# Macaron block with a routed feed-forward: the first unit sorted on TensorE, combination by halves, a shorter attention timetable, scatters ahead of gathers, half of the second bias on VectorE

## What was changed

Routing now transposes the raw rows and multiplies them with a centred router matrix, so that the transposes need not wait for the normalised rows; the standard deviation comes in afterwards. For the first unit, the eight home tiles no longer go through device memory: VectorE builds a one-hot matrix for each expert, TensorE multiplies the rows by it, and ScalarE copies the product into `xT`; its seven overflow tiles are still scattered and loaded. The first bias goes in by one extra matmul into each fold's bank. From the second unit on the home tiles' second bias is added by VectorE in the copy that empties the bank, and TensorE's bias matmul is left out there. The combination waits for half of a gather at a time. The timetable is drawn together: the first unit's tiles begin at tick 10 instead of 30, attention takes 23 ticks instead of 29 and begins 21 ticks after a unit's last up product instead of 24, and layer-2 scatters stand ahead of the gathers of layer 1 that they followed. Ticks go from 308 to 284.

```diff
-    ROUTE_CLOSE = dict(stats=0, var=1, root=2, scale=3, norm=4, hi=6, turn=6, xT=7, lo=7, logits=8, copy=9)
-    PICK_CLOSE = dict(choose=0, count=3, place=4, slots=5, names=6, scatter=6)
+    ROUTE_CLOSE = dict(stats=0, turn=0, var=1, xT=1, root=2, scale=2, logits=2, norm=3, copy=4, hi=5, lo=6)
+    PICK_CLOSE = dict(choose=0, count=1, place=2, slots=3, scatter=4, names=6)
...
+    EARLY = 6
+    ATT = dict(first=0, second=1, stats=2, var=3, norm=4, bias=6, turn=7, xT=8, kv=9, v=10, query=9, q=10, qq=11,
+               kk=12, kxv=14, inverse=15, sums=17, weight=18, project=20, out=21)
...
-    ROUTE_LEN, PICK_LEN, ATT_LEN = 13, 6, 29
+    ROUTE_LEN, PICK_LEN, ATT_LEN = 6, 5, 23
...
-    route0 = {0: 0, 1: 16, 2: 25, 3: 49}
-    pick = {0: 10, 1: 26, 2: 38, 3: 65}
...
-    begin = {0: 30}
+    route0 = {0: 0, 1: 11, 2: 21, 3: 39}
+    pick = {0: 5, 1: 15, 2: 27, 3: 45}
...
+    begin = {0: 10}
+
+    sort_at = {j: begin[0] + 2 * j - (3 if j else 2) for j in range(E)}
+    LOAD0 = 19
...
-                att[b] = max(begin[u] + 2 * tiles[u] + 4 + GAP + 14 * n, att[b - 1] + 14 if b else 0)
+                att[b] = max(begin[u] + 2 * tiles[u] + 5 + HALVES + 14 * n, att[b - 1] + 14 if b else 0)
...
+            if u == 0:
+                return [(E, E + 2), (E + 2, E + 4), (E + 4, tiles[0])]
...
+            def sorted_in(j):
+                act.wait_ge(u_sort, j + 1)
+                s.activation(xT[0][:, :, j * P:(j + 1) * P], ps_b[:, 0:2 * P].rearrange("p (h n) -> p h n", h=2), ACT.Copy).then_inc(u_in, 1)
...
+            def sort_places():
+
+                pre = ps_c[:, 64:64 + TB * E].rearrange("p (t e) -> p t e", e=E)
+                v.scalar_tensor_tensor(out=local[:, :, :], in0=pre, scalar=1.0, in1=mask16[:, 0:TB, :], op0=ALU.add, op1=ALU.mult).then_inc(u_pos, 1)
+
+            def sort_rows(j):
+                dve.wait_ge(u_pos, 1)
+                if j >= 2:
+                    dve.wait_ge(u_sort, j - 1)
+                v.tensor_tensor(sort_s[:, j % 2, :, :], iota1[:, :].unsqueeze(1).to_broadcast((P, TB, P)),
+                                local[:, :, j:j + 1].to_broadcast((P, TB, P)), ALU.is_equal).then_inc(u_pick, 1)
...
-                v.tensor_copy(y_sb[u % 2][:, j, :], down_ps[q % 2][:, 0:D]).then_inc(e_y, 1)
+                if u == 1 and j == 0:
+                    dve.wait_ge(b2_rows, 16)
+                if u and j < E:
+                    v.scalar_tensor_tensor(out=y_sb[u % 2][:, j, :], in0=b2_all[:, j * D:(j + 1) * D], scalar=W1_SCALE,
+                                           in1=down_ps[q % 2][:, 0:D], op0=ALU.mult, op1=ALU.add).then_inc(e_y, 1)
+                else:
+                    v.tensor_copy(y_sb[u % 2][:, j, :], down_ps[q % 2][:, 0:D]).then_inc(e_y, 1)
...
-                if h == 0:
-                    dve.wait_ge(c_got[b], 16 * 2 * TB * (l + 1))
+
+                dve.wait_ge(c_got[b], 16 * (2 * TB * l + TB * (h + 1)))
...
+                for h in range(2):
+                    for b in att_due(n, "first", (h - 1) * EARLY):
+                        combine_first(0, b, h)
+                    for b in att_due(n, "second", (h - 1) * EARLY):
+                        combine_second(0, b, h)
...
-                pe.wait_ge(r_xn, i + 1)
+                if l:
+                    pe.wait_ge(a_res, b + 1)
+                else:
+                    pe.wait_ge(x_in[b], 16)
...
-                    r = nc.tensor.transpose(ps_a[:, t * P:(t + 1) * P], xn[:, i % 2, t, :], ident[:, :])
+                    r = nc.tensor.transpose(ps_a[:, t * P:(t + 1) * P], res[:, b * TB + t, :], ident[:, :])
...
-                mm(fold_ps[k][:, :], centre[:, :], w1_raw[:, es, c * P:(c + 1) * P], start=True, stop=True).then_inc(w1_fold, 1)
+                mm(fold_ps[k][:, :], centre[:, :], w1_raw[:, es, c * P:(c + 1) * P], start=True, stop=False)
+                mm(fold_ps[k][:, :], top[:, k, :], b1_s[:, :], start=False, stop=True).then_inc(w1_fold, 1)
+
+            def sort_unit(j):
+                if j == 0:
+                    pe.wait_ge(r_lo, 1)
+                else:
+                    pe.wait_ge(u_in, j)
+                pe.wait_ge(u_pick, j + 1)
+                for h in range(2):
+                    for t in range(TB):
+                        r = mm(ps_b[:, h * P:(h + 1) * P], x_s[:, t, h, :], sort_s[:, j % 2, t, :], start=(t == 0), stop=(t == TB - 1))
+                r.then_inc(u_sort, 1)
...
+                if u == 0 and j < E:
+                    pe.wait_ge(u_in, j + 1)
...
+                if u and j < E:
+
+                    r.then_inc(e_down, 1)
+                    return
```

More of the change, by code:

```diff
@@ L51, in macaron @@
     units_in = [sum(l == k for l, _ in UNITS) for k in range(LAYERS)]
-    ROUTE_CLOSE = dict(stats=0, var=1, root=2, scale=3, norm=4, hi=6, turn=6, xT=7, lo=7, logits=8, copy=9)
-    ROUTE_WIDE = dict(stats=0, var=1, root=1, scale=3, norm=3, hi=5, turn=8, xT=9, lo=8, logits=11, copy=12)
-    PICK_CLOSE = dict(choose=0, count=3, place=4, slots=5, names=6, scatter=6)
[L58 to L62, removed]
+    ROUTE_CLOSE = dict(stats=0, turn=0, var=1, xT=1, root=2, scale=2, logits=2, norm=3, copy=4, hi=5, lo=6)
+    ROUTE_WIDE = dict(stats=0, turn=1, var=1, root=1, xT=2, scale=3, norm=3, logits=4, copy=5, hi=5, lo=7)
+    PICK_CLOSE = dict(choose=0, count=1, place=2, slots=3, scatter=4, names=6)
+    PICK_WIDE = dict(choose=0, count=2, place=3, slots=4, names=7, scatter=5)
+    EARLY = 6
+    ATT = dict(first=0, second=1, stats=2, var=3, norm=4, bias=6, turn=7, xT=8, kv=9, v=10, query=9, q=10, qq=11,
+               kk=12, kxv=14, inverse=15, sums=17, weight=18, project=20, out=21)
     CLOSE = 2
-    ROUTE_LEN, PICK_LEN, ATT_LEN = 13, 6, 29
+    ROUTE_LEN, PICK_LEN, ATT_LEN = 6, 5, 23
     ARRIVE = 22
-    route0 = {0: 0, 1: 16, 2: 25, 3: 49}
-    pick = {0: 10, 1: 26, 2: 38, 3: 65}
-    fold_at = {(0, 0): 9, (0, 1): 9, (0, 2): 14, (0, 3): 14, (1, 0): 15, (1, 1): 15, (1, 2): 16, (1, 3): 23}
-    up_hi_at = {(0, 0): 11, (0, 1): 12, (0, 2): 13, (0, 3): 14, (1, 0): 15, (1, 1): 16, (1, 2): 17, (1, 3): 24}
-    up_lo_at = {(0, 0): 17, (0, 1): 17, (0, 2): 18, (0, 3): 18, (1, 0): 21, (1, 1): 21, (1, 2): 22, (1, 3): 24}
-    begin = {0: 30}
+    route0 = {0: 0, 1: 11, 2: 21, 3: 39}
+    pick = {0: 5, 1: 15, 2: 27, 3: 45}
+    fold_at = {(0, 0): 4, (0, 1): 7, (0, 2): 7, (0, 3): 7, (1, 0): 8, (1, 1): 10, (1, 2): 11, (1, 3): 12}
+    up_hi_at = {(0, 0): 6, (0, 1): 7, (0, 2): 7, (0, 3): 8, (1, 0): 9, (1, 1): 11, (1, 2): 12, (1, 3): 13}
+    up_lo_at = {(0, 0): 9, (0, 1): 9, (0, 2): 9, (0, 3): 9, (1, 0): 10, (1, 1): 12, (1, 2): 13, (1, 3): 14}
+    begin = {0: 10}
+    sort_at = {j: begin[0] + 2 * j - (3 if j else 2) for j in range(E)}
+    LOAD0 = 19
     for u in range(1, U):
@@ L75, in macaron @@
     GAP = 20
+    HALVES = 16
     att = {}
@@ L161, in macaron @@
         pick2 = sb("pick2", [P, P], F16)
+        iota1 = sb("iota1", [P, P])
+        top = sb("top", [64, 2 * CH, P], F16)
+        local = sb("local", [P, TB, E])
+        sort_s = sb("sort_s", [P, 2, TB, P], F16)
         w1_raw = sb("w1_raw", [P, E, FF])
@@ L174, in macaron @@
         b2_raw = sb("b2_raw", [64, E * D])
+        b2_all = sb("b2_all", [P, E * D])
         b2_s = sb("b2_s", [P, E * D], F16)
         nought = sb("nought", [P, 2 * D], F16)
-        b1_raw = sb("b1_raw", [CH, E * P])
-        b1_s = [sb(f"b1_s{h}", [CH, E * P], F16) for h in range(2)]
+        b1_raw = sb("b1_raw", [64, HALF * P])
+        b1_s = sb("b1_s", [64, HALF * P], F16)
         R4 = LAYERS * BATCH * TB
@@ L252, in macaron @@
         b1_lo = sem("b1_lo")
-        b1_row = [sem(f"b1_row{g}") for g in range(2)]
+        u_pos = sem("u_pos")
+        u_pick = sem("u_pick")
+        u_sort = sem("u_sort")
+        u_in = sem("u_in")
         consts = sem("consts")
@@ L272, in macaron @@
         r_xT = sem("r_xT")
+        r_raw = sem("r_raw")
         r_lg = sem("r_lg")
@@ L344, in load_x, with load_b1 @@
                 sp.dma_start(res[:, b * TB:(b + 1) * TB, :], x_v[b]).then_inc(x_in[b], 16)
[L346 to L353, removed]
+            def load_b1(part, g):
+                r = 32 * part + g * CH
+                sp.dma_start(b1_raw[r:r + CH, :].rearrange("c (e n) -> c e n", e=HALF),
+                             b1[g * HALF:(g + 1) * HALF].rearrange("e (c n) -> c e n", c=CH)).then_inc(b1_in, 16)
             def load_down(g):
@@ L365, in _ @@
             load_x(0)
-            sp.dma_start(wr[:, :], w_router).then_inc(wr_in, 16)
-            sp.dma_start(wr_top[:, :], w_router[0:1, :].to_broadcast((P, E))).then_inc(wr_in, 16)
+            sp.wait_ge(bias_room, 1)
+            for part in range(2):
+                for g in range(2):
+                    load_b1(part, g)
             sp.dma_start(b_r[:, :], row(b_router).to_broadcast((P, E))).then_inc(br_in, 16)
-            sp.dma_start(b1_raw[:, :].rearrange("c (e n) -> c e n", e=E), b1.rearrange("e (c n) -> c e n", c=CH)).then_inc(b1_in, 16)
-            sp.wait_ge(consts, 4)
```

(122 more changed lines are left out.)

92 lines of the change are left out of this document (50 added, 42 removed).

## What the kernel has to compute

```python
def ffn(x, W_router, b_router, W1, b1, W2, b2):           # 8 experts, top 2, D = 128, FF = 512
    flat_x = x.reshape(-1, D)                             # 4 x 512 tokens
    logits = flat_x @ W_router + b_router
    top_vals, top_idx = jax.lax.top_k(logits, 2)
    router_weights = softmax(top 2 of the logits, the others -inf)
    for e in range(8):
        h = relu(flat_x @ W1[e] + b1[e])
        y = h @ W2[e] + b2[e]
        final_output = final_output + y * (router_weights[:, e] * expert_mask)[:, None]

def attn(x, Wqkv, bqkv, Wout, bout):
    q, k, v = split(x @ Wqkv + bqkv)
    q, k = q / norm(q), k / norm(k)
    return (q * sum over tokens (k * v)) @ Wout + bout

x = x + 0.5 * ffn(layernorm(x))
x = x + attn(layernorm(x))
x = x + 0.5 * ffn(layernorm(x))
```

## The kernel as it stood

| | before |
|---|---|
| median of 3 runs | 304.06 us (303.5 to 304.6) |
| the profiled execution | 301.94 us, span 300.1 us, mean granted clock 0.935 |
| TensorE matmul busy | 254.0 us (85%) |
| VectorE, ScalarE, GpSimd busy | 124.5, 129.5, 131.2 us |
| first unit's first tile on TensorE | 34.2 us from the start |
| TensorE's waits | 14.6 us for normalised rows, 6.1 us for sorted tiles, 2.8 us for the choice |

### Its profile

One profiled execution on the slowest core, in us unless ns is written; L12 is line 12 of the kernel. 1 busy time (PEld: TensorE's weight loads), 2 busy tenths in 40 slices (PEclk: granted clock), 3 DMA queues, 4 the chain that ended last, 5 costly groups with the idle time before them and its releaser, 6 DMA issues. The chain is left out here.

```text
span 300.1 us, 8111 instructions
## 1 busy us (share of the span) xinstructions
PE 254.0 (85%) x2824; PEld 241.9 (81%) x2824; DVE 124.5 (41%) x584; ACT 129.5 (43%) x280; POOL 131.2 (44%) x160
## 2 busy tenths in 40 slices
PE   0765599999999999999959999699999999999000
PEld 0423599999999999999958999689999999999000
DVE  2386835335171238441952347232525323114320
ACT  3554433635365637463635438254363533333000
POOL 8146156435555550245613655005653563554450
PEclk9996599999999999999997999899999999999755
DMA  7997612952492277122254212712192229533230
GB/s 208 339 305 256 132 56 81 141 136 67 94 185 81 55 93 149 36 73 55 80 105 108 79 55 64 166 29 73 57 215 64 73 73 156 167 84 108 79 79 9
DMA packets 64303, 33.49 MB, mean 112 GB/s; under 512 B 35943, under 2 KB 60296, under 8 KB 64266
## 3 DMA queue, kind: packets, MB, share of 16 engines
q1 hardware_dynamic: 59114, 22.48, 34.3%
q0 software_dynamic: 4096, 8.40, 10.0%
q10 hardware_dynamic: 1056, 2.10, 2.2%
HBM read 10.00 MB, written 15.07 MB: 84 GB/s over the span
## 5 line engine op out<-in xcount | busy, mean ns | idle before, releaser
L1055 PE MATMUL bank<-w_s,h_s 128*128 128x128 f32 (+1 forms) x960 | 133.5, 283 | 0.0
L570 ACT ACTIVATE h_s<-bank 128x512 f32<-128x512 f32 x120 | 71.4, 595 | 109.1 <-PE bank L1037 107.6
L1055 PEld LDWEIGHTS bank<-w_s,h_s 128*128 128x128 f32 x960 | 117.9, 193 | 0.4
L479 POOL DMA_INDIRECT x_rows<-x_s,slot_i x64 | 63.1, 985 | 80.3 <-issue 34.9
L493 POOL DMA_INDIRECT back<-y_rows,slot_i x64 | 60.8, 950 | 78.1 <-DMA y_rows<-y_sb 35.1
L1035 PE MATMUL bank<-xT,w_s 128*128 128x128 f16 x480 | 88.9, 222 | 6.1 <-DMA xT<-x_rows 6.1
L1036 PE MATMUL bank<-xT,w_s 128*128 128x128 f16 x480 | 88.9, 223 | 0.0
L1037 PE MATMUL bank<-xT,w_s 128*128 128x128 f16 x480 | 88.9, 222 | 0.0
L806 DVE COPY y_sb<-bank 128x128 f32<-128x128 f32 x120 | 34.8, 290 | 119.5 <-PE bank L1057 119.1
L1035 PEld LDWEIGHTS bank<-xT,w_s 128*128 128x128 f16 (+1 forms) x480 | 48.2, 100 | 8.8 <-DMA xT<-x_rows 5.8
L1036 PEld LDWEIGHTS bank<-xT,w_s 128*128 128x128 f16 (+1 forms) x480 | 47.8, 100 | 1.4 <-issue 1.3
(11 more groups left out here) (108 smaller groups left out, 206.1 us busy)
## 6 DMA issues: line engine op xcount, KB each, us to landing
y_rows<-y_sb SPq DMA_DIRECT2D x56, 128.0 KB, 2.0
w_raw<-in_L_ffn_W ACTq DMA_DIRECT2D x2, 1024.0 KB, 8.2
w_s<-in_L_ffn_W SPq DMA_DIRECT2D x8, 256.0 KB, 5.3
x_rows<-nought SPq DMA_DIRECT2D x2, 960.0 KB, 9.2
res<-in_L_attn_x SPq DMA_DIRECT2D x4, 256.0 KB, 4.4
x_rows<-x_s,slot_i POOLq DMA_INDIRECT x64, 2.3
back<-y_rows,slot_i POOLq DMA_INDIRECT x64, 2.5
out<-res SPq DMA_DIRECT2D x3, 256.0 KB, 2.1
```

Source lines behind the costliest of these rows:

```text
L479: g.indirect_dma_start(x_rows[u % ROOMS], bass.IndirectOffsetOnAxis(ap=slot_i[:, l, c, t:t + 1], axis=0), x_s[:, t, :, :].rearrange("p h d ...
L570: s.activation(h_s[:, q % 3, :], up_ps[q % 3][:, :], ACT.Relu).then_inc(e_hi, 1)
L1055: mm(o[:, 0:D], h_s[:, q % 3, c * P:(c + 1) * P], w2_s[c][:, bass.ds(e, D)], start=(c == 0), stop=False, skip_group_check=True)
```

## On the chip

Run time went down by 2.8%.

| | before | after |
|---|---|---|
| median (10 runs each, on the same chips) | 302.79 us | 294.29 us |
| ratio, 95% interval | | 0.9715 (0.9676 to 0.9754) |
| span of the profiled execution | 300.1 us | 292.9 us |
| first unit's first tile on TensorE | 34.21 us | 22.57 us |
| TensorE's last matmul ends | 278.35 us | 271.20 us |

What follows compares the result with a forecast made beforehand. The prediction took TensorE to bound the kernel, at 254 of 300 us busy. Its terms, 9 + 5 + 2 - 2.3 - 1 = 12.7 us gained, gave 291 us, range 283 to 299 (faster 0.89, same 0.04, slower 0.07).

Steps and rivals of the forecast that it cites:

- the idle time at the start: TensorE's idle time before its first matmul and in 20 to 34.2 us: some 9 us left instead of 18, a gain of 9.
- the clock: Behind the idle gaps the clock was 0.88 and 0.95, about 4 us lost; 2 us counted as coming back.
- the waits of the layer-2 units: Waits for sorted tiles, 3.0 and 2.6 us in two stretches behind 150 us, should go: a gain of 5 us.
- the added work and waiting: TensorE's matmuls together 2.3 us dearer, and perhaps 1 us of new VectorE and ScalarE waits in the first unit.
- TensorE bounds the kernel: TensorE is busy 254 of 300 us, nearly without a gap from the first tile; its idle time and work count.
- the first tile was put 17 us earlier: The first unit's first tile comes 17 us earlier, not all of it gained: second folds and next routing move in between.
- the strongest way to a slower kernel: VectorE stands at a delayed gather; TensorE stalls some 3 us in five units and the first: about 306 us; slower 0.07.
- The reason given: In that slower case, a scatter now ahead of a gather delays the gather, so VectorE stands and empties no banks.
- Sorting was sized well: On TensorE, 64 sorting matmuls were to cost 3.8 us.
- The second bias: On TensorE, 56 bias matmuls left out were to give 3.4 us.
- The first bias: On TensorE, eight bias matmuls of four times the columns were to cost 1.9 us.
- The 0.06 us for the step of a 128-column matmul: On TensorE, a 128-column matmul was taken to step at 0.06 us.

## Afterwards

### Why the prediction was right in its sign and size, and where its steps missed

The main cause of the 8.5 us gain is that the first unit's eight home tiles are sorted on TensorE and no longer go through device memory, so that its products begin at 22.6 us instead of 34.2 and TensorE's idle time ahead of them is 6.4 us instead of 18.7. With the sort undone, the start's timetable put back near that of before and the transposes of raw rows kept, the first tile came at 35.2 us, the idle time ahead of it was 14.5 us, and the kernel took 303.7 us, 1.0047 (1.0002 to 1.0093) of before, against 0.9715 (0.9676 to 0.9754) with the sort. So of the idle time gone at the start some 8 us go with the sort, and some 4 with what that run kept, above all the transposes of raw rows (the first began at 3.7 us instead of 8.3). In time the sort is worth 10 us against that run; but that run also had a wait of 4.75 us of its own, for a choice of experts in the first unit, and without it, by estimate, the sort would be worth 5. The forecast was 291 us with a range of 283 to 299; measured were 294.3, against 302.8 before. That the sum came this near is in part luck: of its terms the idle time at the start and the clock were put too low, by 1.9 and 1.8 us, and the waits of the layer-2 units and the added work and waiting came out worse, by 4.2 and 5.1. Step by step:

- *TensorE bounds the kernel, so count its idle time and its work.* This held: idle time, time lost to the lower clock and work add up to the movement of TensorE's end, -11.7 - 3.8 + 8.4 = -7.1 us in the two profiles.
- *The idle time at the start falls by 9 us.* It fell by 12.3 us up to the first tile, 1.4 of which came back as short waits in the first unit: 10.9. That the gain is less than the first tile's shift also held. But the first tile was put 17 us earlier and came 11.6 us earlier: the folds of the up weights run at 1.2 GHz until about 18 us, each with a bias matmul behind it, and the first tile has to wait for four of them.
- *The 5 us of waits for sorted tiles in the layer-2 units go.* This step failed. The waits named went (3.0 and 2.6 us, both gone), but 4.8 us of idle time behind the first unit came in their place, so the net was 0.8. The largest piece is what the prediction gave as the strongest way to a slower kernel, VectorE standing at a gather so that TensorE stalls. It was priced at 3 us in each of five units and came in full in one (the 306 us given for it count these five alone; with the first unit, named beside them, it would be 309): GpSimd reaches the first gather only at 68.1 us, behind the scatters of the second and third unit; VectorE stands 4.15 us at the half it awaits, TensorE stalls 2.1 us, and the mean clock falls to 0.83 for the 10 us around. The reason given, a scatter now ahead of the gather, is not what made it: before, the same scatters stood ahead, and the gather began at 68.8 us. What moved is VectorE, which comes to it at 70.3 us instead of 81.3. The reason given did show in another run without the sort, whose timetable put the fourth unit's scatter ahead of the first gather: TensorE stalled 6.3 us, and the kernel took 308.2 us. With the pause inside the scatters of the second and third unit taken out, the first gather began 1.9 us earlier, that stall and the fall of the clock were gone, the second unit was 3.8 us shorter, and the kernel took 291.3 us. The third, fourth and fifth unit show only 0.6 us of idle time each, at attention's transposes and at a bank that VectorE has yet to empty.
- *About 2 us come back from the clock.* It was 3.8 us: 11.5 us were lost at 1.2 GHz before and 7.7 after. The gaps that had slowed the first, fifth and sixth unit are gone. But the longest slow stretch left is the start itself, up to about 18 us instead of 15, although the folds begin earlier (9.6 us against 11.9). Why is not shown: it ended at 15.7 us with the bias matmuls between the folds left out, but with them in and the sort undone at 14.0 us in one run and 18.8 in the other.
- *The work on TensorE grows by 2.3 us, and 1 us of new waits.* This was the most mis-sized term: what is counted as work grew by 8.4 us. Sorting was sized well, 3.6 us for 3.8. The second bias gave back 2.2 us for 3.4; with it put back on TensorE everywhere its steps grew by 3.1 us, and the kernel took 298.7 us. The first bias cost 2.6 us for 1.9 and the folds another 0.8: a fold with its bias stepped by 2.52 us at 1.2 GHz, a fold alone by 1.70; that the change of weights between them is what isn't hidden is likely, but no run isolated it. Without these matmuls the first tile came 3.1 us earlier, and the kernel took 291.1 us. The rest, 4.1 us, had no term in the sum. It is mostly waiting: some 2.8 us of it lies in 24 steps of the up products, most of them right ahead of a down product, which waits for VectorE and ScalarE, and these waits are too short to show as idle time.

The 0.06 us for the step of a 128-column matmul held at the full clock. The Trainium skill, page "TensorE: Matmul & The Clock Gate", section "Wait — 56ns, not 53.3ns?", has 55.8 ns for it at 2.4 GHz and 107 ns at 1.2 GHz. The trace of the kernel after agrees, with 0.055 to 0.06 us in the first tile and 0.107 us in the stretch at 1.2 GHz from 76.5 us on.

Putting the first batch's attention six ticks later, which was meant to spare VectorE the standing, made it 298.5 us: the stall moved to the second half of the same gather, and the fifth unit's scatter, 4.3 us later, pushed back the third gather behind it by 5.1 us. GpSimd's row of scatters and gathers is what is tight in the middle; asking for them later by six ticks only moved the wait.

### What to carry to other kernels

When a timetable is drawn together, ask which in-order queue now runs without a pause (here GpSimd's scatters and gathers), and which engine will stand in order at its last entry: a wait that goes at one place can come back there. Here the consumer was drawn forward by 11 us and its gather by 0.7. To size an earlier start, lay out the new chain to the first tile at the clock that the first steps show, not at the full one, and count a small matmul that changes the weights by the step that it adds, not by its columns. And undo the parts one by one, and look in each such run for waits that its own timetable makes: here one part stood behind most of the earlier start, one run without it lost 6.3 us to an order of its own, and another had a wait of 4.75 us. The halves of the gather, the shorter attention and the new order of scatters were not undone singly, so what each is worth stays open.

### What was not expected of the hardware

The granted-clock column read 1.00 from the first microsecond on in both profiles, while the steps of the folds show that TensorE was at 1.2 GHz until about 15 us before and 18 us after: the level at the start has to be read from steps. Nor was it the same in every run: with edits that touch only later work, the folds stepped at 1.2 GHz until about 19 us (the scatters without their pause) and 22 us (the second bias on TensorE), and the first tile came 0.9 and 2.2 us later. And the eight scatters of the second and third unit took GpSimd 2.7 and 4.2 us more for one pause to wait for the first four, but leaving the pause out brought the entry behind them forward by only 1.9 us, as the wait for all transfers at the end and the stores that it needs came last instead.
